# A two-layer graph network on one core: the gathered rows' variance as sixteen accumulated squares on ScalarE

## The chip, the core and the metric

The kernel runs on one core of a Trainium2 chip. The metric is the device time of one execution in microseconds; before the change it was 1533.12 us, the median of three runs (1530.29 to 1533.71).

## What is computed

There are 100,000 nodes with 64 features each and 25,000 edges, sorted by destination. The first layer is graph attention, the second a message-passing network; each works on relu(layernorm(x)) and its result is added to x:

```python
h = jnp.maximum(_layernorm(x, axis=-1), 0.0)
x = x + _L0_gnn_ref(h, edge_index, W, att_src, att_dst, bias)      # attention, softmax over edges of a destination, tanh
h = jnp.maximum(_layernorm(x, axis=-1), 0.0)
x = x + _L1_gnn_ref(h, edge_attr_32, edge_index_t, ...)            # gelu messages, summed by destination, gelu update
```

with

```python
m = jnp.mean(x, axis=axis, keepdims=True)
v = jnp.var(x, axis=axis, keepdims=True)
return (x - m) / jnp.sqrt(v + eps)
```

The change is in the variance v of the first layernorm, for those rows of x that are the source or destination of an edge.

## The kernel before

The 25,000 edges are 200 tiles of 125 edges, one edge per partition. Eight tiles make a *pair* (two units of four tiles), so there are 25 pairs. For each tile two indirect transfers on GpSimd's queue (lines 637 and 640) gather the sources' and destinations' rows of x into `keep`; a pair has 16 of them. GpSimd may be four pairs ahead of VectorE (`esum_ok`, line 634 and before).

The first stage is a loop of 28 steps, written out by hand in the same order of steps for each engine. In step k

- pair k is normalised (steps 0 to 24): VectorE sums the rows (`sums_edges`, line 1010), centres them (`centre_edges`, line 1018), ScalarE squares the centred rows into `e_sq` (`square_edges`, line 678), VectorE sums the squares into `e_var` (`variance_edges`, line 1045), ScalarE takes the root (`root_edges`, line 684), and VectorE finishes (`finish_edges`, line 1053 and after);
- the pairs that the table `ATTEND_AT` names go through attention: `weigh`, two transposes on TensorE (line 1524), two scans on VectorE (`running_sums`, line 1213), two products on TensorE (`project`, line 1533), `attend` on VectorE (its first operation is den_eps, line 1222), and `centre_last`, `square_last` (line 711), `variance_last` (l_var, line 1255), `finish_last` for the pair before. Steps 20, 21, 23 and 24 attend two pairs, and have a second round of these at their end;
- the pairs in `SEARCH_AT` are searched for their table index: ScalarE makes `side` (line 692), TensorE turns it into keys (lines 1548 and 1549), VectorE matches (line 1079). Steps 0 to 4 and 16 to 18 search two pairs; the last search is in step 20;
- steps 5, 10, 15, 19 and 22 to 25 hold a chunk of the softmax, whose five operations `softmax_run` stand between l_var and den_eps on VectorE;
- steps 0 to 15 also take a piece of the nodes' dense work.

The variance's place in VectorE's step:

```python
                if js:
                    running_sums(js[0], 1)
                if edges:
                    variance_edges(k)
                if last:
                    variance_last(js[0] - 1)
                if c is not None:
                    softmax_run(c)
```

On ScalarE the order of a step is: the dense work's square, square_edges, side for the next search, square_last, the roots, the softmax's exps, side for a second search, and the rest. TensorE's order in a step with two searches is: keys, transposes, keys (these need the new side), transposes, first product, keys, second product, keys.

When all engines have finished the 28 steps, the dense work on the remaining nodes follows (until about 1190 us), with gathers from a table on GpSimd's queue beside it, then the edges' second layer and the scatter of the results.

Of the kernel before, what the change touches and what calls it, by code (L numbers as in the profile page):

```python
# [16 lines left out]
def gnn_two_layer_kernel(  # L17
# [23 lines left out]
    ALU = mybir.AluOpType  # L41
    ACT = mybir.ActivationFunctionType
    AX = mybir.AxisListType

    N, D = x.shape
# [9 lines left out]
    TP = 2 * TE  # L55
# [37 lines left out]
    def bcast(ap, shape, axis):  # L93
        return ap.unsqueeze(axis).broadcast_to(shape)
# [11 lines left out]
    with ctx:  # L106
        scope = [ctx]

        def sb(name, shape, dt=fp32):
            return scope[0].enter_context(nc.sbuf_tensor(name, shape, dt))  # L110

        def sem(name):
            return ctx.enter_context(nc.semaphore(name))
# [37 lines left out]
        e_cen = sb("e_cen", [P, 2 * TP, D])  # L151
        e_sq = sb("e_sq", [P, 2 * TP, D])
        e_prod = sb("e_prod", [P, 2 * TP, D])
        e_var = sb("e_var", [P, 2 * TP])
# [133 lines left out]
        d_x = sems("d_x", 4)  # L288
        esum_ok = sem("esum_ok")
        ecen_ok = sem("ecen_ok")  # L290
        esq_ok = sem("esq_ok")
        x1s_ok = sem("x1s_ok")
        eprod_ok = sem("eprod_ok")
        edot_ok = sem("edot_ok")
        evar_ok = sem("evar_ok")
        estd_ok = sem("estd_ok")
# [373 lines left out]
        def _(act):  # L670
# [3 lines left out]
            def square_edges(i):  # L674
                act.wait_ge(ecen_ok, i + 1)
                if i >= 1:
                    act.wait_ge(evar_ok, i)
                act.activation(e_sq[:, :, :], e_cen[:, :, :], ACT.Square, scale=D ** -0.5).then_inc(esq_ok, 1)

            def root_edges(i):  # L680
                act.wait_ge(evar_ok, i + 1)
# [248 lines left out]
        def _(dve):  # L930
# [66 lines left out]
            def pair_of(j):  # L997
                return keep[:, TP * j:TP * (j + 1), :, :].rearrange("p t g d -> p (t g) d")
# [7 lines left out]
            def sums_edges(i):  # L1006
                dve.wait_ge(d_x[i % 4], 16 * 2 * TP * (i // 4 + 1))
                if i >= 1:
                    dve.wait_ge(ecen_ok, i)
                dve.tensor_reduce(e_sum, pair_of(i), AX.X, ALU.add).then_inc(esum_ok, 1)  # L1010

            def centre_edges(i):
                dve.wait_ge(esum_ok, i + 1)
                if i >= 1:
                    dve.wait_ge(esq_ok, i)
                    dve.wait_ge(keeph_ok, i)
                    dve.wait_ge(eprod_ok, i)
                dve.scalar_tensor_tensor(out=e_cen[:, :, :], in0=bcast(e_sum, [P, 2 * TP, D], 2),
                                         scalar=-1.0 / D, in1=pair_of(i), op0=ALU.mult, op1=ALU.add)\
                    .then_inc(ecen_ok, 1)  # L1020
# [7 lines left out]
            def dots(i):  # L1028
# [8 lines left out]
                if i >= 1:  # L1037
                    dve.wait_ge(esc_ok, i)
                dve.tensor_reduce(e_dot[:, :], e_prod[:, :, :], AX.X, ALU.add).then_inc(edot_ok, 1)

            def variance_edges(i):
                dve.wait_ge(esq_ok, i + 1)
                if i >= 1:
                    dve.wait_ge(estd_ok, i)
                dve.tensor_reduce(e_var[:, :], e_sq[:, :, :], AX.X, ALU.add).then_inc(evar_ok, 1)  # L1045

            def finish_edges(i):
                t = slice(TP * i, TP * (i + 1))
# [55 lines left out]
            def sums_early(d):  # L1104
                dve.wait_ge(d_xa, 32 * (d + 1))
                if d >= 1:
                    dve.wait_ge(as1_ok, d)
                dve.tensor_tensor(x1a[:, :, :], xa[:, :, :], bcast(tanh_bp, [P, TA, D], 1), ALU.add)\
                    .then_inc(ax1_ok, 1)
                dve.wait_ge(ax1_ok, d + 1)  # L1110
                dve.tensor_reduce(a_sum, x1a[:, :, :], AX.X, ALU.add).then_inc(astat_ok, 1)
                dve.wait_ge(astat_ok, 2 * d + 1)
                if d >= 1:
                    dve.wait_ge(aturn_ps, d)
                dve.scalar_tensor_tensor(out=h1a[:, :, :], in0=bcast(a_sum, [P, TA, D], 2), scalar=-1.0 / D,
                                         in1=x1a[:, :, :], op0=ALU.mult, op1=ALU.add).then_inc(acen_ok, 1)

            def variance_early(d):
                dve.wait_ge(asq_ok, d + 1)
                if d >= 1:  # L1120
                    dve.wait_ge(astd_ok, d)
                dve.tensor_reduce(vara[:, :], resa[:, :, :], AX.X, ALU.add).then_inc(avar_ok, 1)
# [154 lines left out]
            for k in range(STEPS):  # L1277
                js, qs = ATTEND_AT.get(k, ()), SEARCH_AT.get(k, ())
                c = chunk_at.get(k)
                edges = k < PAIRS  # L1280
                last = js and js[0] >= 1
                if k < EARLY:
                    sums_early(k)
                if edges:
                    sums_edges(k)
                    centre_edges(k)
                if c is not None:
                    softmax_rows(c)
                if js:
                    weigh(js[0])  # L1290
                if qs:
                    search(qs[0], 0)
                if k < EARLY:
                    variance_early(k)
                if last:
                    centre_last(js[0] - 1)
                if edges:
                    default_rows(k)
                if js:
                    running_sums(js[0], 0)  # L1300
                if c is not None:
                    softmax_line(c)
                if qs[1:]:
                    search(qs[0], 1)
                if edges:
                    dots(k)
                if 1 <= k <= EARLY:
                    finish_early(k - 1)
                if js:
                    running_sums(js[0], 1)  # L1310
                if edges:
                    variance_edges(k)
                if last:
                    variance_last(js[0] - 1)
                if c is not None:
                    softmax_run(c)
                if k < EARLY:
                    normalise_early(k)
                if qs[1:]:
                    search(qs[1], 0)  # L1320
                elif qs:
                    search(qs[0], 1)
                if js:
                    attend(js[0])
                if edges:
                    finish_edges(k)
                if last:
                    finish_last(js[0] - 1)
                if c is not None:
                    softmax_mask(c)  # L1330
                if qs[1:]:
                    search(qs[1], 1)
                for j in js[1:]:
                    weigh(j)
                    centre_last(j - 1)
                    running_sums(j, 0)
                    variance_last(j - 1)
                    running_sums(j, 1)
                    finish_last(j - 1)
                    attend(j)  # L1340
                if k == STEPS - 1:
                    centre_last(PAIRS - 1)
                    variance_last(PAIRS - 1)
                    finish_last(PAIRS - 1)
# [502 lines left out]
```

## Time and profile before

| what | us |
|---|---|
| median of three runs | 1533.12 |
| lowest and highest | 1530.29, 1533.71 |
| the profiled execution | 1533.06 |
| its span in the trace | 1531.2 |
| VectorE busy | 1175.7 |
| GpSimd busy | 1070.9 |
| TensorE busy | 997.2 |
| ScalarE busy | 797.0 |

The profile is of one execution. An engine's busy time is the sum of its instructions; PE is TensorE, PEld its weight loads, DVE VectorE, ACT ScalarE, POOL GpSimd, SP the queue of most transfers. A share of busy time over the whole span says little here, since the stages have different limits: the rows further down are from single stages and steps. Times in the rows are microseconds from the start of the span, unless marked as ns.

### The profile page before, as it was taken

How to read it: one execution, taken by the hardware profiler on the slowest of the kernel's cores; microseconds unless marked ns; L12 is line 12 of the kernel's file. 1: busy time of each engine (PE TensorE's matmuls, PEld its weight loads, DVE VectorE, ACT ScalarE, POOL GpSimd, SP SyncE). 2: the span in 40 equal slices, each digit the busy share in tenths (PEclk: the TensorE clock that was granted, in tenths of full speed). 3: DMA queues.
4: the chain of work that ended last, by engine and by line, in shares of the span. 5: the costliest groups of instructions: out<-in, count | busy, mean ns of one | idle time of the engine just before them, and what ended most of it. 6: DMA issues, size and time to landing. Idle time of an engine off the chain costs nothing.

```text
span 1531.2 us, 14750 instructions
## 1 busy us (share of the span) xinstructions
PE 997.2 (65%) x3848; PEld 567.1 (37%) x3848; DVE 1175.7 (77%) x1855; ACT 797.0 (52%) x1143; POOL 1070.9 (70%) x808
## 2 busy tenths in 40 slices
PE   2766467577567534442578888888887688888800
PEld 2555345355456534342233333333333222222200
DVE  5888789899999889985899999999996456555400
ACT  1544344343444333332566666666666688888600
POOL 7887888888888888502878786877810177777777
PEclk9676555555656555555688787887888799999855
DMA  3333324344344334323666666765653333333211
GB/s 82 91 82 93 79 61 105 70 105 97 88 94 88 75 65 92 64 67 78 126 165 143 154 145 160 182 145 135 168 146 102 81 78 84 86 80 78 52 18 18
DMA packets 141151, 150.07 MB, mean 98 GB/s; under 512 B 104595, under 2 KB 106727, under 8 KB 141070
## 3 DMA queue, kind: packets, MB, share of 16 engines
q1 hardware_dynamic: 102670, 123.36, 32.4%
q0 software_dynamic: 38400, 25.78, 9.5%
q8 instruction: 32, 0.52, 0.1%
q14 instruction: 49, 0.40, 0.1%
HBM read 90.93 MB, written 58.00 MB: 97 GB/s over the span
## 4 chain that ended last, share of the span: by engine, by line
POOL 35%; PE 24%; issue 18%; DVE 12%; ACT 8%; DMA 3%; SPq 1%; DVEq 0%; ACTq 0%
POOL keep L640 14%; POOL keep L637 14%; POOL out_dram L662 7%; PE psum_all L1683 4%; PE psum_all L1713 4%; PE psum_all L1748 3%; PE psum_all L1702 3%; ACT c1t L820 3%; PE psum_all L1768 2%; DVE n_sum L1357 2%; DVE x1n L1354 2%; PE psum_all L1693 2%; DMA decay<-decay_dram 2%; ACT ends L873 2%; DVE h1n L1361 1%
## 5 line engine op out<-in xcount | busy, mean ns | idle before, releaser
L651 POOL DMA_INDIRECT keep<-table,table_i x200 | 318.6, 1593 | 168.5 <-issue 168.5
L662 POOL DMA_INDIRECT out_dram<-keep,last_idx x200 | 240.8, 1204 | 164.2 <-DVE keep L1479 92.8
L640 POOL DMA_INDIRECT keep<-in_x_dram,dst_i x200 | 261.6, 1308 | 61.0 <-issue 61.0
L637 POOL DMA_INDIRECT keep<-in_x_dram,src_i x200 | 248.8, 1244 | 63.4 <-issue 60.7
L1548 PE MATMUL psum_all<-key_diff,side 100*125 100x126 f32 x400 | 122.5, 406 | 44.8 <-ACT side L692 25.9
L1683 PE MATMUL psum_all<-c1t,wc 96*64 96x500 f32 x336 | 138.5, 783 | 3.5 <-ACT c1t L820 3.5
L1524 PE MATMUL psum_all<-ident,wh 125*65 125x125 f32 x200 | 52.7, 417 | 127.0 <-DVE acc L1213 74.6
L820 ACT ACTIVATE c1t<-psum_all,bc 96x500 f32<-96x500 f32 x168 | 105.7, 666 | 42.6 <-PE psum_all L1713 40.8
L1471 DVE TENSOR_TENSOR_SCAN ends<-same,ends,psum_all 64x500 f32<-64x500 f32 x50 | 62.3, 1247 | 85.4 <-ACT psum_all L889 82.8
L1713 PE MATMUL psum_all<-h1t,wc_bh 64*96 64x500 f32 x168 | 95.5, 650 | 49.2 <-ACT c1t L820 49.2
L1548 PEld LDWEIGHTS psum_all<-key_diff,side 100*125 100x125 f32 x400 | 98.4, 303 | 71.9 <-ACT side L692 36.2
L1549 PE MATMUL psum_all<-key_diff,side 101*125 101x126 f32 x400 | 115.7, 388 | 0.0
L1713 PE MATMUL psum_all<-h1t,wc_h 64*96 64x500 f32 x168 | 92.7, 632 | 18.5 <-ACT c1t L820 17.8
L1549 PEld LDWEIGHTS psum_all<-key_diff,side 101*125 101x125 f32 x400 | 99.2, 305 | 0.0
L1533 PE MATMUL psum_all<-w_ext,acc 65*125 65x65 f32 x400 | 87.0, 397 | 8.2 <-DVE acc L1213 8.2
L1533 PEld LDWEIGHTS psum_all<-w_ext,acc 65*125 65x125 f32 x400 | 84.7, 316 | 9.8 <-DVE acc L1213 9.7
L1524 PEld LDWEIGHTS psum_all<-ident,wh 125*65 125x65 f32 x200 | 35.8, 219 | 139.0 <-issue 80.0
L1702 PE MATMUL psum_all<-ident,h1n 125*128 125x125 f32 x336 | 62.6, 348 | 28.8 <-DVE h1n L1378 28.8
L1702 PEld LDWEIGHTS psum_all<-ident,h1n 125*128 125x128 f32 x336 | 50.0, 182 | 76.8 <-issue 42.8
L806 ACT ACTIVATE n_sq<-h1n 125x1024 f32<-125x1024 f32 x42 | 44.2, 1052 | 60.9 <-DVE h1n L1361 60.9
L684 ACT ACTIVATE e_std<-e_var,ln_eps 125x16 f32<-125x16 f32 x25 | 7.7, 308 | 128.3 <-DVE e_var L1045 128.3
L1213 DVE TENSOR_TENSOR_SCAN acc<-decay,acc,psum_all 65x500 f32<-65x500 f32 x50 | 62.2, 1245 | 12.0 <-DMA decay<-decay_dram 5.1
(199 smaller groups left out, 2484.3 us busy)
## 6 DMA issues: line engine op xcount, KB each, us to landing
xn<-in_x_dram SPq DMA_DIRECT2D x42, 480.0 KB
out_dram<-resn SPq DMA_DIRECT2D x42, 480.0 KB
src_b<-src_dram SPq DMA_DIRECT2D x25, 390.6 KB
decay<-decay_dram SPq DMA_DIRECT2D x25, 253.9 KB
last_dram<-last_t SPq DMA_DIRECT2D x50, 125.0 KB, 3.1
last_b<-last_dram SPq DMA_DIRECT2D x25, 250.0 KB, 5.8
same_b<-same_dram SPq DMA_DIRECT2D x25, 250.0 KB, 6.6
fill_dram<-fill SPq DMA_DIRECT2D x25, 250.0 KB, 4.8
```

What stands on the lines that cost most here:

```text
L637: pool.indirect_dma_start(out=keep[:, t, 0, :], out_offset=None, in_=x, in_offset=bass.IndirectOffsetOnAxis(ap=src_i[:, t:t + 1], axis=0)) ...
L640: pool.indirect_dma_start(out=keep[:, t, 1, :], out_offset=None, in_=x, in_offset=bass.IndirectOffsetOnAxis(ap=dst_i[:, t:t + 1], axis=0)) ...
L651: pool.indirect_dma_start(out=keep[:, t, 0, :], out_offset=None, in_=table, in_offset=bass.IndirectOffsetOnAxis(ap=table_i[:, t:t + 1], ax ...
L662: pool.indirect_dma_start(out=out, out_offset=bass.IndirectOffsetOnAxis(ap=last_idx[:, t:t + 1], axis=0), in_=keep[:, t, 0, :], in_offset= ...
L820: act.activation(c1t[:, q, :], psum[2 + q % 2][0:HC, 0:4 * P], ACT.Gelu, bias=bc1[:, 0:1]).then_inc(c1_ok, 1)
L1524: last = pe.transpose(psum[0][0:D1, i * P:(i + 1) * P], wh[:, s * TE + i, :], ident[0:P, 0:P])
L1533: last = pe.matmul(psum[1 + s][0:P, i * D1:(i + 1) * D1], acc[s][:, i * P:(i + 1) * P], w0_ext[:, :], start=True, stop=True)
L1548: pe.matmul(to, side[0:RR, 0, e], key_diff[0:RR, 0, :], start=True, stop=False)
L1549: last = pe.matmul(to, side[0:RR + 1, 1, e], key_diff[0:RR + 1, 1, :], start=False, stop=True)
L1683: last = pe.matmul(psum[4 + k][q * D:(q + 1) * D, 0:4 * P], wc2[:, :], c1t[:, 2 * k + q, :], start=True, stop=True)
L1702: last = pe.transpose(psum[c // 4][:, (c % 4) * P:(c % 4 + 1) * P], h1n[s][:, 2 * c:2 * c + 2, :].rearrange("p j d -> p (j d)"), ident[0:P ...
L1713: pe.matmul(psum[2 + q][0:HC, 0:4 * P], wc1_bh[D:2 * D, :] if q else wc1_h[:, :], h1t[q * D:(q + 1) * D, k, :], start=True, stop=True).the ...
```

## The change

ScalarE no longer makes one square over all 16 rows' groups (125x1024 elements) but sixteen of 125x64, each of which also gives the sum of its squares, straight into its column of `e_var`. VectorE's sum `variance_edges` goes, with the semaphore `esq_ok`. The last of the sixteen signals `evar_ok`; the next pair's centring waits for that in place of `esq_ok`, and the squares wait until the root of the pair before has read `e_var`. The squares themselves are still written to `e_sq`, which nothing reads any more.

```diff
             def square_edges(i):
                 act.wait_ge(ecen_ok, i + 1)
                 if i >= 1:
-                    act.wait_ge(evar_ok, i)
-                act.activation(e_sq[:, :, :], e_cen[:, :, :], ACT.Square, scale=D ** -0.5).then_inc(esq_ok, 1)
+                    act.wait_ge(estd_ok, i)
+                for g in range(2 * TP):
+                    last = act.activation(e_sq[:, g, :], e_cen[:, g, :], ACT.Square, scale=D ** -0.5,
+                                          accum_out=e_var[:, g:g + 1])
+                last.then_inc(evar_ok, 1)
...
             def centre_edges(i):
                 dve.wait_ge(esum_ok, i + 1)
                 if i >= 1:
-                    dve.wait_ge(esq_ok, i)
+                    dve.wait_ge(evar_ok, i)
                     dve.wait_ge(keeph_ok, i)
                     dve.wait_ge(eprod_ok, i)
...
-            def variance_edges(i):
-                dve.wait_ge(esq_ok, i + 1)
-                if i >= 1:
-                    dve.wait_ge(estd_ok, i)
-                dve.tensor_reduce(e_var[:, :], e_sq[:, :, :], AX.X, ALU.add).then_inc(evar_ok, 1)
...
                 if js:
                     running_sums(js[0], 1)
-                if edges:
-                    variance_edges(k)
                 if last:
                     variance_last(js[0] - 1)
```

Lines behind the squares are two higher than before, those behind `variance_edges` four lower.

VectorE in step 22, between its second scan (`acc`) and `attend` (`den_eps`), before the change:

```order
L1039 TENSOR_REDUCE e_dot<-e_prod 125x16
L1213 SCALAR_TENSOR_TENSOR acc<-decay,acc,psum_all 65x500
L1045 TENSOR_REDUCE e_var<-e_sq 125x16
L1255 TENSOR_REDUCE l_var<-att_out 125x8
L1178 COPY m_run<-psum_all 24x1
L1179 SCALAR_TENSOR_TENSOR m_run<-pen,m_run,e_row 24x125
L1181 TENSOR_TENSOR d_row<-m_run 24x125
L1182 TENSOR_SCALAR d_row<-d_row 24x125
L1183 TENSOR_TENSOR z_row<-e_row,m_run 24x125
L1222 TENSOR_SCALAR den_eps<-psum_all 125x8
```

and with it:

```order
L1041 TENSOR_REDUCE e_dot<-e_prod 125x16
L1209 SCALAR_TENSOR_TENSOR acc<-decay,acc,psum_all 65x500
L1251 TENSOR_REDUCE l_var<-att_out 125x8
L1174 COPY m_run<-psum_all 24x1
L1175 SCALAR_TENSOR_TENSOR m_run<-pen,m_run,e_row 24x125
L1177 TENSOR_TENSOR d_row<-m_run 24x125
L1178 TENSOR_SCALAR d_row<-d_row 24x125
L1179 TENSOR_TENSOR z_row<-e_row,m_run 24x125
L1218 TENSOR_SCALAR den_eps<-psum_all 125x8
```

The sum into e_var has gone; nothing else has moved.

ScalarE in step 17, one of those with two searches (`side` is what TensorE's keys are made from), before the change:

```order
L678 ACTIVATE e_sq<-e_cen 125x1024
L692 ACTIVATE side<-src_b,head_bias 100x1000 x2
L711 ACTIVATE att_out<-l_cen 125x512
L684 ACT_TABLE_LOAD
L684 ACTIVATE e_std<-e_var,ln_eps 125x16
L717 ACTIVATE l_std<-l_var,ln_eps 125x8
L692 ACTIVATE side<-src_b,head_bias 100x1000 x2
```

and with it:

```order
L678 ACTIVATE e_sq,e_var<-e_cen 125x64 x16
L694 ACTIVATE side<-src_b,head_bias 100x1000 x2
L713 ACTIVATE att_out<-l_cen 125x512
L686 ACT_TABLE_LOAD
L686 ACTIVATE e_std<-e_var,ln_eps 125x16
L719 ACTIVATE l_std<-l_var,ln_eps 125x8
L694 ACTIVATE side<-src_b,head_bias 100x1000 x2
```

Sixteen activations stand where one stood, ahead of the side; the table loads are the same.

## Rows read from the trace of the kernel before

**Rows 1.** Stages: us, busy us (count) of PE, PEld, DVE, ACT, POOL, clock, DMA share, GB/s.

```profile
0.00:540.60 540.60, 335.18 (x1472) 266.26 (x1472) 464.49 (x1022) 217.36 (x292) 434.02 (x347) 0.62 0.38 87
540.60:720.60 180.00, 77.47 (x332) 64.44 (x332) 150.49 (x293) 63.03 (x88) 81.61 (x66) 0.50 0.31 67
```

**Rows 2.** GpSimd's waits to 700 us: who waited for what, total, times, longest.

```profile
POOL keep L640 <- issue: 61.0, 200, 0.3
```

**Rows 3.** VectorE's timeline: start, us, what; steps 17, 20 and 23 begin.

```profile
463.42 1.23 DVE L1010 TENSOR_REDUCE psum_all<-keep 125x16 f32<-125x1024 f32 x1 [0.66 <-DMA keep<-in_x_dram,dst_i]
...
540.60 1.23 DVE L1010 TENSOR_REDUCE psum_all<-keep 125x16 f32<-125x1024 f32 x1 [7.50 <-DMA keep<-in_x_dram,dst_i]
...
618.38 1.22 DVE L1010 TENSOR_REDUCE psum_all<-keep 125x16 f32<-125x1024 f32 x1
```

**Rows 4.** Line 1045 on its own (ns: shortest, median, longest; first and last start).

```profile
L1045 DVE TENSOR_REDUCE e_var<-e_sq x25: 1187/1190/1209, 43.1 to 660.5; 125x16 f32<-125x1024 f32 x25
```

**Rows 5.** Timelines of VectorE and TensorE in steps 21 and 22.

```profile
584.59 0.17 DVE L1222 TENSOR_SCALAR den_eps<-psum_all 125x8 f32<-125x8 f32 x1 [0.33 <-PE psum_all L1533]
...
610.18 1.19 DVE L1045 TENSOR_REDUCE e_var<-e_sq 125x16 f32<-125x1024 f32 x1
611.29 0.67 DVE L1255 TENSOR_REDUCE l_var<-att_out 125x8 f32<-125x512 f32 x1
...
613.43 0.17 DVE L1222 TENSOR_SCALAR den_eps<-psum_all 125x8 f32<-125x8 f32 x1
...
582.61 1.94 PE L1533 MATMUL psum_all<-w_ext,acc 65*125 65x65 f32 x8 [0.79 <-DVE acc L1213]
...
610.32 1.94 PE L1533 MATMUL psum_all<-w_ext,acc 65*125 65x65 f32 x8 [0.92 <-DVE acc L1213]
```

**Rows 6.** ScalarE: groups by line and shape (busy, mean ns), then its timeline in step 22.

```profile
L678 ACT ACTIVATE e_sq<-e_cen 125x1024 f32<-125x1024 f32 x25 | 26.4, 1057 | 67.8 <-DVE e_cen L1018 67.8
L672 ACT ACTIVATE tanh_b<-tanh_b 125x64 f32<-125x64 f32 x1 | 0.3, 256 | 14.8 <-DMA bm<-in_L_gnn_b_m_dram 14.8
...
600.63 1.06 ACT L678 ACTIVATE e_sq<-e_cen 125x1024 f32<-125x1024 f32 x1 [1.29 <-DVE e_cen L1018]
604.43 0.63 ACT L711 ACTIVATE att_out<-l_cen 125x512 f32<-125x512 f32 x1 [2.73 <-DVE l_cen L1248]
605.08 1.28 ACT L684 ACT_TABLE_LOAD   x1
611.40 0.31 ACT L684 ACTIVATE e_std<-e_var,ln_eps 125x16 f32<-125x16 f32 x1 [5.05 <-DVE e_var L1045]
...
613.61 0.31 ACT L698 ACTIVATE decay_row<-d_row 24x125 f32<-24x125 f32 x1
613.82 0.29 ACT L699 ACTIVATE w_row<-z_row 24x125 f32<-24x125 f32 x1
```

**Rows 7.** Timelines of ScalarE, TensorE and VectorE in steps 16, 17 and 18.

```profile
442.79 2.15 ACT L692 ACTIVATE side<-src_b,head_bias 100x1000 f32<-100x1000 f32 x2 [1.75 <-PE psum_all L1549]
...
469.08 0.79 PE L1548 MATMUL psum_all<-key_diff,side 100*125 100x126 f32 x2 [1.35 <-ACT side L692]
...
475.67 0.38 PE L1549 MATMUL psum_all<-key_diff,side 101*125 101x126 f32 x2
478.23 1.09 PE L1533 MATMUL psum_all<-w_ext,acc 65*125 65x65 f32 x8 [2.18 <-DVE acc L1213]
...
481.53 0.16 DVE L1222 TENSOR_SCALAR den_eps<-psum_all 125x8 f32<-125x8 f32 x1
...
503.11 1.78 PE L1533 MATMUL psum_all<-w_ext,acc 65*125 65x65 f32 x8
...
506.15 0.15 DVE L1222 TENSOR_SCALAR den_eps<-psum_all 125x8 f32<-125x8 f32 x1
```

**Rows 8.** GpSimd's last gather of pair 23, and the median time to landing.

```profile
610.75 1.21 POOL L640 DMA_INDIRECT keep<-in_x_dram,dst_i  x1 [0.30 <-issue]
...
keep<-in_x_dram,dst_i POOLq DMA_INDIRECT x200, 2.9
```

More of the change, by code:

```diff
@@ L290, in gnn_two_layer_kernel @@
         ecen_ok = sem("ecen_ok")
-        esq_ok = sem("esq_ok")
         x1s_ok = sem("x1s_ok")
```

## The prediction

> **What bounds the kernel now.** I read the busy time by stage first. The change works only in the first stage, the 28 steps that end at 720.6 us; what comes behind contains nothing that it touches. In the first stage VectorE is busy for 464.5 of 540.6 us and 150.5 of 180.0, ScalarE for 217.4 and 63.0 [rows 1]: there is room on ScalarE on average.
>
> Next the waits of GpSimd. It issues the 400 gathers that fetch the rows of x, and waits for nothing but its own issue, 0.3 us each [rows 2]. So the gathers keep their own pace, whatever the other engines do, as long as their four-pair lead is not used up.
>
> Then the places where VectorE meets a gather, the sum of each pair's rows at line 1010, one per step [rows 3]. Step 17 begins at 463.42 after a wait of 0.66 us for the gather, step 20 at 540.60 after 7.50 us of waiting. None of steps 21 to 24 waits for a gather; step 23, at 618.38, stands for them. The stage is thus two parts. Up to 540.6 us GpSimd's gathers set the pace, and VectorE's time is free as far as it ends in a wait for them. From 540.6 to 720.6 us the pace is set by VectorE and its round trips to TensorE.
>
> **The change, part by part.** *The removed sum.* 25 reductions of 1190 ns go from VectorE [rows 4]. Back to back with the next instruction one is worth less: in step 22 it starts at 610.18 and the next one (l_var) at 611.29, so 1.11 us each. The 20 of steps 0 to 19 are worth nothing: step 20 begins when its gather lands, and what they free goes into waits such as the 7.50 us. The five of steps 20 to 24 lie in the part that VectorE sets.
>
> Four of these five count. In step 22 what follows is l_var, the softmax's five operations and den_eps at 613.43, which also needs the product of TensorE that begins at 610.32 and takes 1.94 us, so ends at 612.26 [rows 5]. Without the sum den_eps would start at 613.43 - 1.11 = 612.32: the whole 1.11 comes out, with 0.06 to spare. Steps 23 and 24 have the same operations in the same order, so the same holds. Step 20 has a search between the two, and no wait at den_eps. In step 21 there is neither softmax nor search in between: den_eps at 584.59 already waits 0.33 us for the product that ends at 582.61 + 1.94 = 584.55. Nothing comes out there; the wait grows by 1.11. So the gain is 4 x 1.11 = 4.4 us, if each step starts earlier by what was saved before it. The gathers allow that: the last one of pair 23 is issued at 610.75, is 1.21 us on GpSimd, and with the median landing of 2.9 us is there by 613.7 to 614.9 [rows 8], while step 23 would start at 618.38 - 2.2 = 616.2. The loads of decay are issued behind VectorE's own results and move with them.
>
> *The sixteen squares.* One Square of 1057 ns becomes sixteen of 64 elements, each with an accumulated sum. No row shows an accumulated sum on ScalarE, so I bound it. Low end: the one row with 64 elements is the tanh at 256 ns; two short activations whose durations are 0.31 and 0.29 start only 0.21 apart, so 0.10 overlaps [rows 6]; 16 x 0.155 = 2.5 us, as if the sum came free. High end: each sum needs a second short operation of the same 0.30 kind and nothing overlaps: 16 x 0.56 = 8.9 us. I take a second short operation, but overlapped as the two exps are: 0.155 + 0.21 = 0.365 each, 5.8 us for sixteen, 4.7 more than now. That is nearest to rows 6, where short operations do overlap.
>
> The Trainium skill (ScalarE: Activation LUTs, What ACT_TABLE_LOAD costs) gives an activation with immediates 186 ns + 0.833 ns per element, with some 93 ns of overlap back to back; by it sixteen would take an estimated 16 x 146 + 93 ns = 2.4 us before any readout of the sums, which is my low end. The trace's 256 ns for 64 elements is 17 ns above its formula.
>
> *Where ScalarE's extra 4.7 us goes.* Behind the squares on ScalarE stand the side operations that TensorE needs for its keys, then square_last, then the roots. In steps 20 to 24 there is no side operation left. In step 22 the squares start at 600.63 [rows 6]; l_var, which the next root needs, would then end at 610.18 + 0.67 = 610.85. In between ScalarE has the squares, square_last 0.63, a table load 1.28 and the root 0.31, so squares of up to 10.22 - 2.22 = 8.0 us delay nothing. 5.8 fits. The root of e_var no longer waits for VectorE and comes earlier.
>
> In steps 16 to 18 the sides are needed at once. In step 17 TensorE's keys wait for ScalarE's side (the start at 469.08 after 1.35 us of idling), and the chain keys, transposes, product, keys runs to 475.67 + 0.38 = 476.05, then the product that ends in den_eps takes 1.09 [rows 7]. With the squares 4.7 longer that is 476.05 + 4.7 + 1.1 = 481.9 against 481.53 now: 0.4 late, and up to 2 more if keys and product slow down as the product of step 18, 1.78 for 1.09. Step 16 has 1.75 us of waiting ahead of its side to give, and comes 0 to 2 late; in step 18 the second product starts at 503.11 and takes 1.78: 504.9 + 4.7 = 509.6 against 506.15, 3.5 late. In total 3.9 to 7.9 us. The reserve ahead of step 20 is 0.66 + 7.50, and 1.11 from step 19's removed sum: 9.3 us. So it is absorbed, but this is the narrow place. Steps 0 to 4 also have two searches, but wait some 3 us for a gather in each, and steps 5 to 15 need the next side only after the first product of the step.
>
> Sum: the profiled execution took 1533.06 us, which is also within 0.1 of the median of three (1533.12). 1533.06 - 4.4 = 1528.6 us.
>
> **Rivals.** *A: the squares use the reserve up.* Each further us of squares costs 1 us in each of the three steps. From 0.43 us each (6.9 us) they are 3.3 us later than above, 9.2 us with the middle of 3.9 to 7.9, as much as the reserve. At 0.5 each, 8.0 us, step 20 would start some 3.3 us late and 4.4 - 3.3 leaves a gain of 1.1: about 1532. For it: the exposed order of steps 16 to 18; against it: rows 6 show short operations overlapping.
>
> *B: slower.* The same mechanism at the high end: squares of over some 8.3 us, 0.52 each, where reserve and gain together, 13.7 us, are used up. At 8.9 each of the three steps comes 3.1 us later than above, 13.2 to 17.2 in all, 3.9 to 7.9 beyond the reserve; in steps 22 to 24 the roots come 0.9 late as well, 2.7 us, and the 4.4 are still gained: 2 to 6 us slower, about 1537. By the Trainium skill's rule (ScalarE: Activation LUTs, Rules for kernel authors) multiplications and additions belong on VectorE rather than ScalarE; this rival is what that rule would look like here.
>
> *C: the sum is not on the path where I put it.* The 0.06 us between den_eps and its product in steps 22 to 24 is small. If TensorE's product comes a little later, or the load of decay sets the next step, two of the four savings are lost and the gain is 1 to 3 us: 1531. For it: the chain through 540.6 to 720.6 passes TensorE and loads of decay several times; against it: these follow VectorE's own operations, which move too.
>
> *D: no effect at all,* if the gathers moved later with the rest. Rows 2 and 3 speak against it; I give it little.
>
> **How the numbers follow.** A measurement of this kernel can tell about 0.2%, 3.1 us, from no change. The forecast (gain 3.4 to 5.6, the latter if step 21 gains too) gets 0.62, A 0.12, C and D together 0.16, B 0.10. Faster by over 0.2% takes nearly all of the forecast and little else: 0.60. Within 0.2%: A, C, D and the rest of the forecast, 0.29. Slower: B and a bit of A, 0.11. The range goes from all five savings with 1 us for the spread of runs, 1526.5, to 1535.5, which takes in A, C, D and the mild end of B.
>
> **What would show it.** In the profile after: the span of sixteen squares in one step (forecast 5.8 us, right for the argument from 2.5 to 6.9); step 20's sum of rows at line 1012 still at 540 to 541 us, with a wait for the gather that is shorter than 7.5 us; the time from there to the end of the stage 4.4 us shorter, with steps 20, 22, 23 and 24 shorter by 1.1 each and step 21 unchanged, its den_eps now waiting 1.4 us. A step 20 without a gather wait and starting later than 541 is A or B. Steps 22 to 24 shorter by less than 0.8 are C. The prediction is wrong if the squares take over 6.9 us, or if what is saved up to 720 us comes back behind it.

## The result and the profile after

The changed kernel takes 1523.34 us (median of four, 1521.49 to 1523.81) against 1532.34 us before (median of four, 1530.29 to 1533.71): ratio 0.9939, 95% interval 0.9926 to 0.9953. It is faster by 9.0 us; the forecast was 4.4, and the range ended at 1526.5.

The profiled span went from 1531.2 to 1522.0 us, so 9.2 us are to be found. Three stages, cut where step 20 begins and where the first gather from the table starts on GpSimd (715.62 us before, 706.43 after), with the columns of [rows 1]:

```profile
0.00:535.45 535.45, 337.00 (x1472) 270.35 (x1472) 442.94 (x1001) 271.58 (x912) 428.36 (x347) 0.60 0.38 88
535.45:706.43 170.98, 77.46 (x332) 64.43 (x332) 144.92 (x287) 76.49 (x243) 79.13 (x62) 0.50 0.32 68
706.43:1522.00 815.57, 586.03 (x2044) 237.08 (x2044) 560.83 (x542) 516.89 (x764) 560.83 (x400) 0.80 0.47 112
```

The same cuts before, of which the first is in [rows 1]:

```profile
540.60:715.62 175.02, 77.47 (x332) 64.44 (x332) 150.43 (x292) 62.56 (x88) 77.55 (x63) 0.50 0.31 67
715.62:1531.20 815.58, 584.52 (x2044) 236.41 (x2044) 560.82 (x542) 517.11 (x764) 559.34 (x400) 0.80 0.47 112
```

The last stage is as long as it was (815.57 and 815.58). The middle one is 4.04 us shorter, near the forecast of 4.4. The first one is 5.15 us shorter, where the forecast was nothing. VectorE's timeline, the sum of the rows at the start of steps 17, 20, 21, 22, 23 and 24, answers to [rows 3]:

```profile
458.98 1.23 DVE L1012 TENSOR_REDUCE psum_all<-keep 125x16 f32<-125x1024 f32 x1 [0.34 <-DMA keep<-in_x_dram,dst_i]
...
535.45 1.23 DVE L1012 TENSOR_REDUCE psum_all<-keep 125x16 f32<-125x1024 f32 x1 [7.40 <-DMA keep<-in_x_dram,dst_i]
...
564.23 1.22 DVE L1012 TENSOR_REDUCE psum_all<-keep 125x16 f32<-125x1024 f32 x1
...
591.59 1.22 DVE L1012 TENSOR_REDUCE psum_all<-keep 125x16 f32<-125x1024 f32 x1
...
611.38 1.22 DVE L1012 TENSOR_REDUCE psum_all<-keep 125x16 f32<-125x1024 f32 x1
...
640.00 1.22 DVE L1012 TENSOR_REDUCE psum_all<-keep 125x16 f32<-125x1024 f32 x1
```

Step 20 still begins when its gather lands, after a wait of the same size (7.40, before 7.50), only 5.15 us sooner: the gather itself came sooner. So VectorE's freed time did not go into a longer wait here; GpSimd ran faster. Its groups of instructions say the same (the columns are busy us, mean ns, and the idle time ahead); the destinations' 200 gathers had 261.6 us before:

```profile
L639 POOL DMA_INDIRECT keep<-in_x_dram,dst_i x200 | 257.3, 1287 | 61.0 <-issue 61.0
L636 POOL DMA_INDIRECT keep<-in_x_dram,src_i x200 | 249.0, 1245 | 63.6 <-issue 60.7 <-DMA dst_i<-in_dst_cols_dram 2.9
```

The time between gathers is what it was, 61.0 us [rows 2]. What changed is how long one takes. Most take 1.21 us, and 400 of those would be 484 us; the two groups have 506.3 here and had 510.4 before. Some gathers are longer, and fewer or less so after the change.

The sixteen squares, in ScalarE's groups and then in its timeline in step 21 (they stand against [rows 6]):

```profile
L678 ACT ACTIVATE e_sq<-e_cen 125x64 f32<-125x64 f32 x400 | 95.8, 241 | 61.1 <-DVE e_cen L1020 61.1
L678 ACT ACTIVATION_READ_ACCUMULATOR e_sq<-e_cen 125x1 f32 x400 | 74.7, 187 | 0.0
```

```profile
566.74 0.26 ACT L678 ACTIVATE e_sq<-e_cen 125x64 f32<-125x64 f32 x1 [1.29 <-DVE e_cen L1020]
566.90 0.19 ACT L678 ACTIVATION_READ_ACCUMULATOR e_sq<-e_cen 125x1 f32 x1
566.99 0.24 ACT L678 ACTIVATE e_sq<-e_cen 125x64 f32<-125x64 f32 x1
...
570.48 0.19 ACT L678 ACTIVATION_READ_ACCUMULATOR e_sq<-e_cen 125x1 f32 x1
570.57 0.61 ACT L713 ACTIVATE att_out<-l_cen 125x512 f32<-125x512 f32 x1
```

Each square is followed by an instruction of its own that reads the accumulator, 187 ns, and the pair repeats every 0.24 us: 566.74 to 570.67, 3.9 us for sixteen.

Step 21 did what was foreseen: den_eps now waits 1.46 us (0.33 in [rows 5]). The first scan of the step waits 1.22 us (1.49 before), by the profile for "issue", that is for nothing that it shows; probably it is the load of decay, which was issued 4.4 us ahead of it:

```profile
571.24 1.25 DVE L1209 TENSOR_TENSOR_SCAN acc<-decay,acc,psum_all 65x500 f32<-65x500 f32 x1 [1.22 <-issue]
...
578.05 0.17 DVE L1218 TENSOR_SCALAR den_eps<-psum_all 125x8 f32<-125x8 f32 x1 [1.46 <-PE psum_all L1527]
```

### The profile page after: what moved, and what is told of

Same layout as the page of the kernel before. It is cut to its first block, busy times and chain, and to the rows that moved or that the text cites. A ratio compares the mean times of both kernels' runs of the same rounds, so it can differ in the third digit from the quotient of the medians.

```text
span 1522.0 us, 15476 instructions
## 1 busy us (share of the span) xinstructions
PE 1000.5 (66%) x3848; PEld 571.9 (38%) x3848; DVE 1148.7 (75%) x1830; ACT 865.0 (57%) x1918; POOL 1068.3 (70%) x808
## 4 chain that ended last, share of the span: by engine, by line
POOL 35%; PE 24%; issue 18%; DVE 12%; ACT 8%; DMA 3%; SPq 1%; DVEq 0%; ACTq 0%
POOL keep L639 14%; POOL keep L636 13%; POOL out_dram L661 7%; PE psum_all L1677 5%; PE psum_all L1707 4%; PE psum_all L1742 3%; ACT c1t L822 3%; PE psum_all L1696 3%; PE psum_all L1762 2%; DVE n_sum L1351 2%; DVE x1n L1348 2%; PE psum_all L1687 2%; DMA decay<-decay_dram 2%; ACT n_sq L808 2%; ACT ends L875 2%
## 5 line engine op out<-in xcount | busy, mean ns | idle before, releaser
L639 POOL DMA_INDIRECT keep<-in_x_dram,dst_i x200 | 257.3, 1287 | 61.0 <-issue 61.0
L678 ACT ACTIVATE e_sq<-e_cen 125x64 f32<-125x64 f32 x400 | 95.8, 241 | 61.1 <-DVE e_cen L1020 61.1
L694 ACT ACTIVATE side<-src_b,head_bias 100x1000 f32<-100x1000 f32 x50 | 53.4, 1116 | 42.7 <-PE psum_all L1543 24.3
```

What stands on the lines that cost most here:

```text
L639: pool.indirect_dma_start(out=keep[:, t, 1, :], out_offset=None, in_=x, in_offset=bass.IndirectOffsetOnAxis(ap=dst_i[:, t:t + 1], axis=0)) ...
L678: last = act.activation(e_sq[:, g, :], e_cen[:, g, :], ACT.Square, scale=D ** -0.5, accum_out=e_var[:, g:g + 1])
```

## Why some gathers are longer

The long gathers were laid beside VectorE's instructions. Before the change, in step 13, three of the sixteen gathers for pair 14 are longer than 1.21 us; GpSimd's timeline of the kernel before:

```profile
369.17 2.25 POOL L640 DMA_INDIRECT keep<-in_x_dram,dst_i  x1 [0.30 <-issue]
...
376.27 1.43 POOL L640 DMA_INDIRECT keep<-in_x_dram,dst_i  x1 [0.30 <-issue]
...
382.55 1.66 POOL L640 DMA_INDIRECT keep<-in_x_dram,dst_i  x1 [0.30 <-issue]
```

and what VectorE did then, with the removed sum between the first and the second:

```profile
369.14 1.20 DVE L1033 SCALAR_TENSOR_TENSOR e_prod<-e_cen,att_vec 125x1024 f32<-125x1024 f32 x1
...
373.27 1.19 DVE L1045 TENSOR_REDUCE e_var<-e_sq 125x16 f32<-125x1024 f32 x1
...
375.92 0.69 DVE L1137 TENSOR_TENSOR s1a<-x1a,h1a 125x512 f32<-125x512 f32 x1
...
382.43 0.69 DVE L1274 TENSOR_TENSOR keep<-x_dst,h_last 125x512 f32<-125x512 f32 x1
```

One rule gives all three. If a gather starts while VectorE is in an instruction with two inputs from SBUF, one that had begun at least 0.03 us before, the gather is longer: the extra is that instruction's end less the gather's start less 0.13. First: e_prod ends at 370.34, and 370.34 - 369.17 - 0.13 = 1.04; the gather has 2.25 - 1.21 = 1.04. Second: s1a ends at 376.61, 0.21 by the rule, 0.22 measured. Third: the write to keep ends at 383.12, 0.44 and 0.45. An instruction that begins with the gather or later costs nothing, and neither does one with an operand in PSUM, or a reduction: 10 gathers started inside the e_var sum in the kernel before, 33 were under way during some part of it, and none was longer by it. There is one exception: behind the scan of line 1213 e_prod counts from the scan's start, and the extra reaches 2.1 us. The scan itself costs nothing: 27 gathers started inside one with something other than e_prod behind it, and none was longer. Over the 400 gathers of the kernel before, the rule with the four instructions e_prod, s1a, x_dst and the write to keep gives 25.7 us extra where 26.8 are measured (each gather less 1.209), over those of the change 23.9 for 22.7 (one gather that was not held makes 2.2 of the 23.9).

The Trainium skill (SBUF — State Buffer, SBUF: two separate sides, on who interferes with whom) states that a VectorE instruction with two SBUF inputs contends with a GpSimd instruction that reads SBUF, and that reductions never contend on trn2. The trace agrees on both, with the numbers above; here the reader is taken to be the gather, which has its column of indices in SBUF.

Steps 8 to 16 wait at most 0.8 us for their gather before the change, and most of them last as long as sixteen gathers, 16 x 1.51 = 24.2 us and the extra of 1.4 to 2.9. So the two engines run in step, and gathers meet the same instructions in one step after the other. The removed sum stands ahead of s1a and of the write to keep: without it these come 1.1 us earlier. By instruction, the extra was e_prod 17.3, keep 4.3, s1a 2.3, x_dst (line 1239) 1.9 us, and became 19.5, 0.6, 1.4 and 0.2: keep, s1a and x_dst together lose 6.3, e_prod itself gains 2.2. (x_dst stands ahead of the removed sum; its part must come from the gathers' own changed starts.)

What counts for step 20 is the extra up to the last gather of pair 20. It fell from 23.1 to 17.3 us: keep gave 3.6, x_dst 1.5 and s1a 0.9, and e_prod nothing. The gather itself, before the change and after it, starts 5.58 us earlier:

```profile
534.99 1.21 POOL L640 DMA_INDIRECT keep<-in_x_dram,dst_i  x1 [0.30 <-issue]
```

```profile
529.41 1.21 POOL L639 DMA_INDIRECT keep<-in_x_dram,dst_i  x1 [0.30 <-issue]
```

The same holds in all twelve traces of this study: the start of that gather, less the extra up to it, is 511.3 to 512.3 us, while the extra goes from 4.0 us (lvar) to 25.2 (keep_sum). So what moves the gathers is this extra, to within 1 us.

Step 13 after the change, GpSimd's one long gather and VectorE:

```profile
366.86 3.10 POOL L639 DMA_INDIRECT keep<-in_x_dram,dst_i  x1 [0.31 <-issue]
...
373.29 1.21 POOL L636 DMA_INDIRECT keep<-in_x_dram,src_i  x1 [0.30 <-issue]
...
379.36 1.21 POOL L636 DMA_INDIRECT keep<-in_x_dram,src_i  x1 [0.30 <-issue]
```

```profile
366.51 1.24 DVE L1209 TENSOR_TENSOR_SCAN acc<-decay,acc,psum_all 65x500 f32<-65x500 f32 x1
367.68 1.20 DVE L1035 SCALAR_TENSOR_TENSOR e_prod<-e_cen,att_vec 125x1024 f32<-125x1024 f32 x1
...
373.34 0.69 DVE L1133 TENSOR_TENSOR s1a<-x1a,h1a 125x512 f32<-125x512 f32 x1
...
379.84 0.69 DVE L1270 TENSOR_TENSOR keep<-x_dst,h_last 125x512 f32<-125x512 f32 x1
```

The first gather starts inside the scan and is held to the end of e_prod, 368.88 - 366.86 - 0.13 = 1.89, as measured. The second starts 0.05 us ahead of s1a and the third 0.48 ahead of the write to keep: neither is longer.

That is the theory (**T1**): the change gave 4.0 us behind step 20 by time off VectorE, and some 5 us ahead of it because instructions with two SBUF inputs came to stand elsewhere against the gathers. Its rivals: **T2**, the 5 us come from VectorE's own shorter time or the gathers' data; **T3**, the longer squares cost something that hides more gain.

## The experiments

Of each kernel the table gives the median, the ratio to before with its 95% interval, the busy time of the 400 gathers, the start of step 20 (w: it waited for its gather) and the time from there to the first gather from the table. Each ratio is to runs of the kernel before on the same chip, with medians of 1531.5 to 1533.2. The last three columns are from one traced execution each, and executions of one kernel differ: the twelve of keep_sum took 1527.89 to 1537.29 us, and the traced one 1536.15. The last stage, in which no edit changes anything, lasts 811.9 to 816.9 us in the twelve traces.

| kernel | us | ratio | gathers | step 20 | from there |
|---|---|---|---|---|---|
| before | 1532.34 | 1 | 510.4 | 540.60 w | 175.02 |
| the change | 1523.34 | 0.9939 (0.9926 to 0.9953) | 506.3 | 535.45 w | 170.98 |
| late | 1528.92 | 0.9963 (0.9949 to 0.9978) | 511.2 | 540.85 w | 171.72 |
| early | 1525.98 | 0.9948 (0.9930 to 0.9967) | 504.8 | 534.79 w | 175.88 |
| keep_sum | 1531.56 | 0.9984 (0.9971 to 0.9997) | 513.3 | 543.43 w | 176.47 |
| sum_end | 1526.48 | 0.9964 (0.9952 to 0.9977) | 502.7 | 537.66 | 173.75 |
| delay | 1526.51 | 0.9964 (0.9950 to 0.9977) | 506.6 | 540.95 | 170.21 |
| no_sum | 1518.57 | 0.9920 (0.9905 to 0.9934) | 503.6 | 531.31 w | 170.12 |
| reorder | 1538.36 | 1.0045 (1.0027 to 1.0064) | 503.7 | 545.77 | 178.83 |
| attp_before | 1515.83 | 0.9897 (0.9880 to 0.9915) | 491.8 | 524.45 | 175.29 |
| attp_after | 1516.55 | 0.9875 (0.9854 to 0.9896) | 492.8 | 526.30 w | 172.16 |
| lvar | 1509.58 | 0.9858 (0.9842 to 0.9875) | 488.8 | 522.18 w | 169.71 |

**late and early: where the gain is.** The change in steps 20 to 24 alone, and in steps 0 to 19 alone; the new waits of the squares and the centring stand in all steps of both.

```diff
+                if i >= 20:          # early: i < 20
+                    for g in range(2 * TP):
+                        last = act.activation(e_sq[:, g, :], ..., accum_out=e_var[:, g:g + 1])
+                    last.then_inc(evar_ok, 1)
+                    return
                 act.activation(e_sq[:, :, :], e_cen[:, :, :], ACT.Square, scale=D ** -0.5).then_inc(esq_ok, 1)
...
             def variance_edges(i):
+                if i >= 20:          # early: i < 20
+                    return
```

> Sixteen accumulated squares and no sum on VectorE only in steps 20 to 24; steps 0 to 19 as before the change. Theory (the gathers of steps 0 to 20 got faster because VectorE's instructions that read two tiles in SBUF now fall at other moments of a gather): the gathers up to pair 20 are as before, the last one of pair 20 starts at 535.0, step 20 begins at 540.6, and only the part behind it gains, 4.0 us in all as the traces of before and after show: 1528.3. Rival (what was saved in steps 0 to 19 was never needed and the 9 us come from the last steps or from behind the stage): the full 9 us, 1523.3.

> The change only in steps 0 to 19; steps 20 to 24 as before it. Theory: steps 0 to 19 are those of the changed kernel, the last gather of pair 20 starts at 529.4, step 20 begins at 535.5 and the gain is the 5.15 us by which it is earlier: 1527.2. Rival: no gain, 1532.3.

late leaves step 20 where it was (540.85) and shortens what follows by 3.3 us; early brings step 20 to 534.79, and what follows is 0.9 us longer. So the two parts of the gain are separate, and the part ahead of step 20 is real. The spans, 1527.2 and 1526.5, are 4.0 and 4.7 below 1531.2 and add up to 8.7 of the 9.2. The ratios add up less well, 0.37% and 0.52% against 0.61% for the whole, but each is known only to 0.14 to 0.19%.

**keep_sum and sum_end: time off VectorE, or place.** Both have the sixteen squares and also the old sum, into a spare tile. keep_sum has it in its old place, sum_end at the very end of the step.

```diff
+            def spare_sum(i):
+                dve.wait_ge(evar_ok, i + 1)
...
+                dve.tensor_reduce(e_spare[:, :], e_sq[:, :, :], AX.X, ALU.add).then_inc(espare_ok, 1)
...
                     running_sums(js[0], 1)
+                if edges:            # keep_sum: here
+                    spare_sum(k)
...
                     attend(j)
+                if edges:            # sum_end: here
+                    spare_sum(k)
```

> The changed kernel with the removed sum put back at its old place on VectorE, into a spare tile. Theory: VectorE's instructions fall as before the change, so the gathers take 510.9 us again (27.3 above 400 times 1.209), step 20 begins at 540.6 within 1 us, and the time is that of before, 1532.3, up to 1 us more. Rival (the sixteen squares on ScalarE made the gathers faster, or cost or gain something themselves): step 20 stays near 535.5, 1527 to 1529.

> As the kernel with the sixteen squares and the sum put back into a spare tile, but with that spare sum at the very end of each step instead of in the old place: the same instructions and the same total work as there, only that everything between the old place and the end of the step stands 1.1 us earlier, as in the changed kernel. Theory (what the change gave ahead of step 20 came from these operations standing elsewhere against the gathers, in steps 8 to 16 the same gathers meet s1a and the sum into keep in every step, not from VectorE's time): gathers' excess up to pair 20 17 to 20 us instead of 25.6, step 20 at 534 to 538 instead of 543.4; the four sums behind step 20 are paid again, so 1526 to 1530. Rival (what counted was the time off VectorE): step 20 within 1.5 us of 543.4 and time within 2 us of the run with the sum in its old place, 1531 to 1534.

This is the pair that decides between T1 and T2: the same instructions, with the spare sum some 8.6 us later in the step (in step 13 of sum_end its old place was reached at 372.90, and it starts at 381.54). GpSimd's long gathers in step 13 of keep_sum are those of before, to 0.06 us:

```profile
371.20 2.31 POOL L641 DMA_INDIRECT keep<-in_x_dram,dst_i  x1 [0.30 <-issue]
...
378.35 1.44 POOL L641 DMA_INDIRECT keep<-in_x_dram,dst_i  x1 [0.30 <-issue]
...
384.64 1.66 POOL L641 DMA_INDIRECT keep<-in_x_dram,dst_i  x1 [0.30 <-issue]
```

and in sum_end's step 13 one is left, with e_prod on VectorE:

```profile
368.93 2.12 POOL L638 DMA_INDIRECT keep<-in_x_dram,src_i  x1 [0.31 <-issue]
```

```profile
368.77 1.20 DVE L1038 SCALAR_TENSOR_TENSOR e_prod<-e_cen,att_vec 125x1024 f32<-125x1024 f32 x1
...
381.54 1.21 DVE L1050 TENSOR_REDUCE e_spare<-e_sq 125x16 f32<-125x1024 f32 x1
...
537.66 1.22 DVE L1015 TENSOR_REDUCE psum_all<-keep 125x16 f32<-125x1024 f32 x1
```

The rule again: 369.97 - 368.93 - 0.13 = 0.91, extra 0.91. Over the stage e_prod's extra is 15.7 us and that of the other three 2.8, where keep_sum has 20.5 and 8.2. Step 20 now begins without a wait, so here VectorE's time is the limit again, 5.8 us ahead of keep_sum's. The last gather of pair 20 starts 9.0 us earlier than keep_sum's (528.43 for 537.43), and the extra up to it is 16.5 for 25.2. T2 said the same step 20 for both and falls. The ratios alone would decide less, as their intervals overlap (up to 0.9977 and from 0.9971).

keep_sum missed its own forecast in part: step 20 was to be at 540.6 within 1 us and came at 543.43, with 3.0 us more extra than before the change. So the sum's old place does not bring back the same starts of all gathers, and why is not shown. Its time is near that of before, 0.16% below.

**attp_before and attp_after: the product without its second SBUF input.** att_vec moves to free columns of PSUM, so that e_prod has one SBUF input; the same in the kernel before and in the changed one.

```diff
-        att_vec = sb("att_vec", [P, 2 * D])
...
+        att_vec = stat[:, 336:336 + 2 * D]
```

> The changed kernel with the attention vector att_vec in PSUM in place of SBUF, so that VectorE's e_prod reads one tile in SBUF and one in PSUM. In the trace of the changed kernel 14 gathers are longer where they meet e_prod, by 10.1 us in all, and some of the 10.5 us that lie at the scans ahead of it end with e_prod too. Theory (a gather waits when it meets an instruction of VectorE that reads two tiles in SBUF): the excess of the gathers falls from 23.2 to 5 to 12 us, step 20 begins 4 to 9 us earlier (527 to 531), until VectorE itself is the limit, and the time is 1515 to 1519. Rival (the gathers are longer because VectorE is busy at all, or because of traffic): excess 23, time 1523 or up to 2 us more for the operand in PSUM.

> The kernel before with att_vec in PSUM instead of SBUF, the sum on VectorE left in place; nothing else. Theory (a gather gets longer when VectorE is in an instruction with two SBUF inputs 0.13 us after its start; e_prod is the commonest of them): the products then have one SBUF input, the gathers' excess over 400 x 1.209 us falls from 27.3 to about 10 us, up to pair 20 from 23.6 to about 8, the last gather of pair 20 starts at 519 to 522 and step 20 at 526 to 529 instead of 540.6, unless VectorE, with 1.11 us more per step than in the changed kernel with the same edit, has become the limit; the stage behind keeps its length. Time 1519 to 1523. Rival (the gathers' length was set by their data or by memory, and the same edit on the changed kernel worked through the shorter VectorE time): no change of the excess, 1531 to 1535.

The gathers of attp_before, by group, and its step 20:

```profile
L640 POOL DMA_INDIRECT keep<-in_x_dram,dst_i x200 | 246.0, 1230 | 61.0 <-issue 61.0
L637 POOL DMA_INDIRECT keep<-in_x_dram,src_i x200 | 245.8, 1229 | 63.6 <-issue 60.7 <-DMA dst_i<-in_dst_cols_dram 2.9
```

```profile
524.45 1.22 DVE L1010 TENSOR_REDUCE psum_all<-keep 125x16 f32<-125x1024 f32 x1
```

The 400 gathers lose 18.6 us of their extra, step 20 begins 16.2 us sooner, and the kernel is 16 us faster than before by a move of 128 columns. e_prod itself is as long as it was (1.21 us on average in both). 16 gathers still start inside e_prod and 32 inside a scan; together they have 0.04 us extra. The rest, with two SBUF inputs each, goes on as before (keep 3.8 us, x_dst 2.9). This is the clearest result of the study.

It came out faster than expected (1519 to 1523), and shows something else: on top of this edit the change is worth nothing that can be told from these runs, 1516.55 us against 1515.83, with ratios of 0.9875 and 0.9897 whose intervals overlap. Behind step 20 it still gives 3.1 us; but ahead of it attp_before needs no help, since VectorE with the sum takes 25.1 us a step where gathers alone take 24.2, and attp_after's gathers met a little more (1.6 us up to pair 20).

**reorder: another phase, the same work.** The kernel before with default_rows behind dots.

```diff
-                if edges:
-                    default_rows(k)
                 if js:
                     running_sums(js[0], 0)
...
                 if edges:
                     dots(k)
+                    default_rows(k)
```

> The kernel before with default_rows moved behind dots in VectorE's order: the same instructions, the same total work, only other moments for the products with two SBUF inputs. Theory (which gathers meet such an instruction is a matter of phase): the gathers' excess changes by 1 to 8 us, either way, and step 20 and the time move by the same amount, 1528 to 1540. Rival (the 5 us that step 20 moved under the change come from the work that was removed, not from the phase): step 20 within 1 us of 540.6, time within 1 us of before.

The gathers lost 6.7 us of their extra with nothing removed, as T1 has it. But step 20 did not follow: it begins 5.2 us later and without a wait, so VectorE's new order was itself slower. As a test of what moves step 20 it is inconclusive, and the time was in the expected span for another reason than the expected one.

**delay: is there a reserve behind the squares?** Three more full squares and a short operation ahead of everything that waits for the variance, 3.5 us per step.

```diff
+                last.then_inc(esq_ok, 1)
+                for n in range(3):
+                    act.wait_ge(esq_ok, 4 * i + n + 1)
+                    last = act.activation(e_sq[:, :, :], e_cen[:, :, :], ACT.Square, scale=D ** -0.5)
...
+                act.activation(e_spare[:, :], e_var[:, :], ACT.Square).then_inc(evar_ok, 1)
```

> The changed kernel with three more full squares and a short operation on ScalarE behind the sixteen, ahead of everything that waits for the variance: 3.9 us become about 7.4 per step. My reading of the reserve (up to step 20 the sides come late in steps 16 to 18 but the waits for gathers take it; from step 20 on the root is needed some 10 us after the squares begin, with 8.0 us for the squares at the most): step 20 within 4 us of 535.5, the 24 steps behind no longer by more than 1 us, time 1522 to 1528. Rival (the order on ScalarE has no such reserve): 3.5 us more in each of the steps 20 to 24 and in steps that wait for no gather, 1535 or more.

From step 20 on nothing is longer (170.21 against 170.98), as the 8.0 us of room in the prediction's step 22 said. In step 17 TensorE's keys wait for ScalarE's side; in the changed kernel, then in delay:

```profile
467.51 0.79 PE L1542 MATMUL psum_all<-key_diff,side 100*125 100x126 f32 x2 [4.68 <-ACT side L694]
```

```profile
477.80 0.79 PE L1550 MATMUL psum_all<-key_diff,side 100*125 100x126 f32 x2 [8.20 <-ACT side L702]
```

8.20 - 4.68 = 3.52: TensorE is exposed there to all of the extra. Step 19 begins 12.75 us later than in the changed kernel (521.53 against 508.78), and step 20 5.5 us later, with no wait left. That is the prediction's rival A at work, with squares of 7.4 us in place of 3.9, though I had expected step 20 within 4 us.

**no_sum: what the longer squares cost.** One square as before and no sum anywhere; the root is taken from 16 squares, so the kernel leaves out the variance.

```diff
+                act.activation(e_sq[:, :, :], e_cen[:, :, :], ACT.Square, scale=D ** -0.5).then_inc(evar_ok, 1)
...
+                act.activation(e_std[:, :], e_sq[:, :, 0], ACT.Sqrt, bias=ln_eps[:, 0:1]).then_inc(estd_ok, 1)
```

> The changed kernel with one square per pair as before and no sum at all on any engine, the root taken from 16 of the squares: the variance is left out. It shows what the longer time on ScalarE costs. Theory (nothing, the extra 2.8 us are hidden): from step 20 on as in the changed kernel, within 0.5 us; what comes ahead of step 20 differs by the phase of the gathers only, some us either way; time 1518 to 1527. Rival (the sixteen squares cost something that the removed sum covers): the stretch behind step 20 shorter by over 1 us, and 1516 to 1520 in all.

Behind step 20 it is 0.9 us shorter than the change, between what the theory (0.5) and T3 (over 1) said. Ahead of step 20 it is 4.1 us shorter, and its gathers are 2.7 us less busy, while step 20 waits for the gather in both. So behind step 20 the longer squares cost at most 0.9 us directly; the rest goes with the gathers, and could again be their phase. T3 is small, not nil.

**lvar: a version that beats both.** attp_after, and the stage's other variance likewise by eight accumulated squares.

```diff
+                for g in range(TP):
+                    last = act.activation(att_out[:, g, :], l_cen[:, g, :], ACT.Square, scale=D ** -0.5,
+                                          accum_out=l_var[:, g:g + 1])
+                last.then_inc(lvar_ok, 1)
...
             def variance_last(j):
-                dve.tensor_reduce(l_var[:, :], att_out[:, :, :], AX.X, ALU.add).then_inc(lvar_ok, 1)
```

> The changed kernel with att_vec in PSUM, and the other variance of the stage (l_var, 0.67 us on VectorE, once per pair) made likewise by eight accumulated squares of 64 elements. Theory: ahead of step 20 nothing, since gathers set the pace (16 of them take 24.2 us, VectorE has less); from step 20 on the eight l_var of steps 20 to 27 come off VectorE, 0.6 us each where no round trip to TensorE covers them, and ScalarE takes some 1.3 us more for each: step 20 at 524 to 528, 1511 to 1515. Rival (ScalarE, with table loads and roots in the same chain, becomes late for finish_last): the stage behind step 20 no shorter or longer, 1516 to 1520.

1509.58 us, 22 less than the kernel before beside it (1531.49), and less than the 1511 to 1515 expected. The median is 7 us below attp_after's, but the ratios, 0.9858 and 0.9875, are 0.17% apart and their intervals overlap. Behind step 20 it is 2.5 us shorter, in the expected way. The expected nothing ahead of step 20 was wrong again in the same manner: step 20 begins 4.1 us sooner, with gathers that are 4.0 us less busy:

```profile
L638 POOL DMA_INDIRECT keep<-in_x_dram,dst_i x200 | 245.7, 1229 | 61.0 <-issue 61.0
L635 POOL DMA_INDIRECT keep<-in_x_dram,src_i x200 | 243.1, 1215 | 63.6 <-issue 60.7 <-DMA dst_i<-in_dst_cols_dram 2.9
```

## Why the prediction was wrong

- **The step that failed:** "So the gathers keep their own pace, whatever the other engines do", and with it "The 20 of steps 0 to 19 are worth nothing". The view that it rested on showed that GpSimd waits for nothing but its own issue [rows 2], which is true before and after. It says nothing of how long a gather takes. Mean 1308 ns beside a usual 1.21 us was to be seen in the groups of instructions, and 27 us of extra in all; that they stood beside VectorE's instructions with two SBUF inputs was to be seen in the two timelines. The runs showed in its place: up to pair 20 the gathers were 5.8 us shorter in sum, 4.5 of it because s1a and the write to keep met fewer of them (keep_sum against sum_end shows the same), and step 20 came 5.15 us sooner. This is nearly the whole miss, 9.0 for 4.4.
- **The sum behind step 20:** 4 x 1.11 = 4.4 foreseen, 4.04 measured. Steps 20, 23 and 24 with what follows gave 1.12, 1.06 and 1.13. Step 22 gave 0.46: its first scan now waits 0.58 us, which it did not before; the profile names nothing that it waits for, and the load of decay, issued 4.9 us ahead of it, is the likely cause. Step 21 gave 0.27 where nothing was foreseen: its first scan waits 1.22 us for 1.49. den_eps of step 21 waits 1.46 for 1.4.
- **The sixteen squares:** 5.8 us forecast between 2.5 and 8.9, 3.9 measured. The separate second operation was right, 187 ns; but more of it lies beside the next square than the exps of [rows 6] suggested.
- **The reserve of steps 16 to 18:** 2.9 us more on ScalarE made the three steps no longer together (74.3 us, before 75.2), but the narrow place is real. Step 17 takes 26.3 us for 24.6, with a sum less on VectorE, as TensorE's keys now wait 4.68 us for the side (1.35 in [rows 7]); steps 16 and 18 are 1.5 and 1.1 shorter. delay shows that each further us reaches TensorE there, 3.52 us for 3.5, and that step 20's wait is what pays for it.
- **The rivals:** A and B did not come about, since the squares were short; delay shows A's mechanism at work, and B's time, with squares of over 8 us, was not tried. Of C, the small margin at den_eps held in step 22 (no wait there); it was the step's first scan that took 0.6 us. D, that the gathers move with the rest, was named and given little: they moved, though the other way and for another reason.

## What to carry to other kernels

An engine that "waits for nothing" can still be slowed by another: compare the durations of its equal instructions before taking its pace as fixed. Where GpSimd issues gathers on the path, look at which of VectorE's instructions take two inputs from SBUF; putting one small operand into PSUM gave here 16 us, nearly twice what the whole change gave. Where two engines run in step over many iterations, adding or removing one instruction shifts everything behind it against the other engine in the same way each time, so an edit "off the path" can move the path by us in either direction: give it a term of both signs in the range.

## What the runs showed of the hardware

- A gather of 1.21 us on GpSimd took up to 3.3 us (1.21 and 2.1) when it started inside one of VectorE's instructions with two SBUF inputs (or inside the scan ahead of e_prod), and lasted until 1.08 us (1.21 - 0.13) after that instruction's end. Who began first decided it, to 0.01 us: in the twelve profiles the gathers that began 0.02 us or less after one of the four instructions named above, or after such a scan, were not held, those from 0.03 us on, with over 0.13 us of it left, were, but for one at 0.05. Shorter instructions with two SBUF inputs, of 0.5 us or less, fit less well: several gathers for which the rule gives 0.07 to 0.3 us had nothing. Why a scan with a PSUM input hands the gather on to the e_prod behind it stays open; it was not tried apart.
- An accumulated sum on ScalarE is an instruction of its own, 187 ns at 125x1, and a 64-element square with it repeats every 0.24 us. By the Trainium skill (ScalarE: Activation LUTs, What ACT_TABLE_LOAD costs) a 64-element activation would take an estimated 186 + 53 = 239 ns; the trace's 241 agrees, and the pair's repeat is 0.09 us above the 0.146 that this gives back to back.
